# Two banks for turned edges, a shared bank for one-hots, and partition ends through DRAM in a graph attention kernel

### Which function is being tuned?

```python
def mish(x):
    return x * jnp.tanh(jax.nn.softplus(x))
n = nodes.shape[0]                                   # 6250 nodes, 206250 edges, 4 heads of 32
sent = jnp.einsum('ef,fhd->ehd', nodes[senders], Ws_k) + Ws_b
e_att = sent + jnp.einsum('ef,fhd->ehd', edges, We_k) + We_b
recv = jnp.einsum('ef,fhd->ehd', nodes[receivers], Wr_k) + Wr_b
logits = jnp.einsum('ehd,do->eho', mish(e_att + recv), attn_w) + attn_b
seg_max = jax.ops.segment_max(logits, receivers, num_segments=n)
w = jnp.exp(logits - seg_max[receivers])
denom = jax.ops.segment_sum(w, receivers, num_segments=n)
w = w / denom[receivers]
msg = (w * e_att).reshape(e_att.shape[0], N_HEADS * HEAD_DIM)
out_nodes = jax.ops.segment_sum(msg, receivers, num_segments=n)
# the caller: layernorm(x + out_nodes); the receivers come sorted
```

### What was edited?

The turned edges alternate between two PSUM banks, where they had one. The turned one-hots of two groups (8 x 128 columns of bf16) fill one bank, are turned together in even groups, and are copied by one ScalarE instruction; they had two half-used banks and one copy per group. The ends of the partitions are no longer turned by TensorE and copied by ScalarE, but for the last window: SyncE stores `far_ends` and a new VectorE copy, `ends_val`, to DRAM with 8 bytes per packet, and loads them again as 4 rows. `items` stands in SyncE's order right after the load of edges, receivers and receiver indices for the window two later. The sums of the next window's group 1 move from group 6 to group 5.

```diff
-SUM_NEXT = {5: [0], 6: [1], 7: [2, 3]}
+SUM_NEXT = {5: [0, 1], 7: [2, 3]}
...
-        onehotT = sb("onehotT", [P, 2, GT, P])
+        onehotT = sb("onehotT", [P, 2, 2 * GT, P])
...
-        ps_edgeT = ps("ps_edgeT", [P, GT, P])
-        ps_turned = [ps(f"ps_turned{i}", [P, 512]) for i in range(2)]
+        ps_edgeT = [ps(f"ps_edgeT{i}", [P, GT, P]) for i in range(2)]
+        ps_turned = ps("ps_turned", [P, 512])
...
+            def turn_far(w, b):
+
+                wait_apart(sp, prep, w * PREP + PREP, past_sp)
+                sp.dma_start(far_dram.rearrange("h p k -> p h k"), far_ends[:, b, :, :]).then_inc(far_stored, 16)
+
+            def items(w, b):
+
+                wait_apart(sp, far_stored, w * 16 + 16, past_sp)
+                if not isinstance(w, int) or w > 0:
+                    wait_apart(sp, seg, w * SEG, past_sp)
+                sp.dma_start(item_far[:, :, :], far_dram).then_inc(far_landed, 16)
+                wait_apart(sp, ends_ready, w + 1, past_sp)
+                sp.dma_start(val_dram.rearrange("h p k -> p h k"), ends_val[:, :, :]).then_inc(val_stored, 16)
+                wait_apart(sp, val_stored, w * 16 + 16, past_sp)
+                sp.dma_start(item_val[:, :, :], val_dram).then_inc(val_landed, 16)
+                if there(w + 2):
+                    wait_apart(sp, far_landed, w * 16 + 16, past_sp)
+                    turn_far(w + 1, 1 - b)
...
             with sp.Fori(2, W // 2 - 1) as i:
                 load(i * 2, 0, i * (2 * S) - M)
+                items(i * 2 - 2, 0)
                 next_senders(1, i, i * (2 * S) + (S - M))
                 finish(i * 2 - 3, 1)
                 load(i * 2 + 1, 1, i * (2 * S) + (S - M))
+                items(i * 2 - 1, 1)
                 next_senders(0, i + 1, i * (2 * S) + (2 * S - M))
                 finish(i * 2 - 2, 0)
...
-                wait(pe, edgeT_ready, at(w, g) - 1)
+                wait(pe, edgeT_ready, at(w, g) - 2)
...
-                pe.wait_ge(onehot_ready, at(w, g))
-                wait(pe, onehotT_ready, at(w, g) - 2)
-                if ends:
-                    ends(q)
-                for j in range(n):
-                    tr = nc.tensor.transpose(turned(q)[:, j, :], halves(OHv[:, b, a + j, :]), ident_half[:, :])
-                tr.then_inc(onehotT_ps, 1)
+                if g % 2 == 0:
+                    pe.wait_ge(onehot_ready, at(w, g + 1))
+                    wait(pe, onehotT_ready, pair_at(w, g) - 1)
+                    for j in range(2 * n):
+                        tr = nc.tensor.transpose(turned[:, j, :], halves(OHv[:, b, a + j, :]), ident_half[:, :])
+                    tr.then_inc(onehotT_ps, 1)
...
-                act.wait_ge(onehotT_ps, at(w, g))
-                wait(act, z_ps, at(w, g) - 2)
-                if ends:
-                    items(q, ends)
-                nc.scalar.copy(onehotT[:, q, 0:n, :], turned(q)).then_inc(onehotT_ready, 1)
+            def copy_onehotT(w, b, g):
+                act.wait_ge(onehotT_ps, pair_at(w, g))
+                wait(act, z_ps, at(w, g) - 3)
+                nc.scalar.copy(onehotT[:, g // 2 % 2, :, :], turned).then_inc(onehotT_ready, 1)
...
+                if there(w + 1):
+                    dve.wait_ge(seg, base + 3)
+                    nc.vector.tensor_copy(ends_val[:, :, :], row_max[:, :, 0:T:T - 1]).then_inc(ends_ready, 1)
...
             def maxima_over_partitions(w):
                 base = w * SEG + SEG_A
-                dve.wait_ge(items_ready, w * 2 + 1)
+                if there(w + 1):
+                    dve.wait_ge(far_landed, w * 16 + 16)
+                else:
+                    dve.wait_ge(items_ready, 1)
...
-                dve.wait_ge(items_ready, w * 2 + 2)
+                if there(w + 1):
+                    dve.wait_ge(val_landed, w * 16 + 16)
+                else:
+                    dve.wait_ge(items_ready, 2)
```

More of the change, by code:

```diff
@@ L99, in gat_kernel @@
         z_dram = nc.dram_tensor("z_rows", [E, D], F32).ap()
+        far_dram = nc.dram_tensor("far_rows", [H, P, 2], F32).ap()
+        val_dram = nc.dram_tensor("val_rows", [H, P, 2], F32).ap()
         logit_dram = nc.dram_tensor("logit_rows", [E, H], F32).ap()
@@ L121, in gat_kernel @@
         pen_tail = sb("pen_tail", [P, 2, T])
-        far_ends = sb("far_ends", [P, 2, 2, H])
+        far_ends = sb("far_ends", [P, 2, H, 2])
+        ends_val = sb("ends_val", [P, H, 2])
         logit = sb("logit", [P, 2, H, T])
@@ L210, in gat_kernel @@
         ps_ratio = ps("ps_ratio", [P, GT, D])
[L213 to L218, removed]
+        turned = ps_turned[:, :].bitcast(BF16).rearrange("p (t n) -> p t n", n=P)
+        turned_ends = ps_turned[0:H, 0:2 * P]
         def halves(ap):
@@ L288, in gat_kernel @@
         seg = sem("seg")
+        far_stored = sem("far_stored")
+        far_landed = sem("far_landed")
+        ends_ready = sem("ends_ready")
+        val_stored = sem("val_stored")
+        val_landed = sem("val_landed")
         items_ready = sem("items_ready")
@@ L304, in at, with pair_at @@
             return w * NG + g + 1
+        def pair_at(w, g):
+            return w * (NG // 2) + g // 2 + 1
         def wait(eng, s, value):
@@ L397, in gat_kernel @@
         g_logit, g_max, g_tmax, g_newmax, g_shift, g_w, g_sum_w = [col(8 + H * c, H) for c in range(7)]
-        p_edge = ps_edgeT[:, 0, 0:GN]
+        p_edge = ps_edgeT[0][:, 0, 0:GN]
         p_z = ps_z[0][0:GN, 0, :]
         p_dst = ps_z[1][0:GN, 0, 0:GN]
-        p_logit = ps_turned[0][0:GN, :].rearrange("p (h n) -> p h n", n=P)[:, :, 0:GN]
+        p_logit = ps_turned[0:GN, :].rearrange("p (h n) -> p h n", n=P)[:, :, 0:GN]
         p_sum = ps_sum[0:GN, 0:ZC]
@@ L603, in general_dve @@
                 step(V.tensor_scalar(g_out, g_y, mv[0:GN, 0:1], rstd[0:GN, 0:1], ALU.subtract, ALU.mult))
-        xT_ps = [ps_edgeT, ps_ratio]
+        xT_ps = ps_edgeT
         xs_ps = ps_z
@@ L711, in _ @@
             load(2, 0, 2 * S - M)
+            turn_far(0, 0)
+            items(0, 0)
             next_senders(1, 1, 3 * S - M)
             load(3, 1, 3 * S - M)
+            items(1, 1)
             next_senders(0, 2, 4 * S - M)
@@ L723, in _ @@
             load(W - 3, 0, (W - 3) * S - M)
+            items(W - 5, 0)
             next_senders(1, W // 2 - 1, (W - 2) * S - M)
@@ L726, in _ @@
             load(W - 2, 1, (W - 2) * S - M)
+            items(W - 4, 1)
             next_senders(0, W // 2, E - CAP)
@@ L729, in _ @@
             load(W - 1, 0, E - CAP)
+            items(W - 3, 0)
             finish(W - 4, 1)
+            items(W - 2, 1)
             finish(W - 3, 0)
@@ L817, in _ @@
                     pe.wait_ge(x_landed[0], 16)
-                    nc.tensor.transpose(ps_turned[0][:, 0:P], x_in[:, 0, :], ident[:, :]).then_inc(s_first_ps, 1)
+                    nc.tensor.transpose(ps_turned[:, 0:P], x_in[:, 0, :], ident[:, :]).then_inc(s_first_ps, 1)
                 if i == FIRST_XR:
@@ L834, in count_unsorted, with turn @@
                     .then_inc(s_count, 1)
-            def turn(w, b, k, g, ends=None):
+            def turn(w, b, k, g):
                 a, n = GROUPS[g]
@@ L845, in turn @@
                 for j in range(n):
-                    tr = nc.tensor.transpose(ps_edgeT[:, j, :], edge_buf[:, b, a + j, :], ident[:, :])
+                    tr = nc.tensor.transpose(ps_edgeT[q][:, j, :], edge_buf[:, b, a + j, :], ident[:, :])
                 tr.then_inc(edgeT_ps, 1)
-                pe.wait_ge(onehot_ready, at(w, g))
-                wait(pe, onehotT_ready, at(w, g) - 2)
-                if ends:
-                    ends(q)
-                for j in range(n):
-                    tr = nc.tensor.transpose(turned(q)[:, j, :], halves(OHv[:, b, a + j, :]), ident_half[:, :])
-                tr.then_inc(onehotT_ps, 1)
+                if g % 2 == 0:
[4 more added lines that the diff above has]
+                    tr.then_inc(onehotT_ps, 1)
             def turn_senders(g):
@@ L859, in turn_senders @@
                 pe.wait_ge(gath_landed[0][g], 16 * n)
-                pe.wait_ge(edgeT_ready, at(0, g))
+                wait(pe, edgeT_ready, at(0, g) - 1)
                 for j in range(n):
-                    tr = nc.tensor.transpose(ps_edgeT[:, j, :], gath[0][:, a + j, :], ident[:, :])
+                    tr = nc.tensor.transpose(ps_edgeT[(g + 1) % 2][:, j, :], gath[0][:, a + j, :], ident[:, :])
                 tr.then_inc(senders_ps, 1)
@@ L871, in products @@
                 pe.wait_ge(edgeT_ready, at(w, g))
-                pe.wait_ge(onehotT_ready, at(w, g))
+                pe.wait_ge(onehotT_ready, pair_at(w, g))
                 wait(pe, z_ready, at(w, g) - 2)
@@ L882, in products @@
                         nc.tensor.matmul(ps_z[q][:, j, :], sendersT[:, q, j, :], ws_sb[:, :], start=False, stop=False)
-                    mm = nc.tensor.matmul(ps_z[q][:, j, :], onehotT[:, q, j, :], xr_buf[:, b, :],
```

(52 more changed lines are left out.)

### What did one profiled run look like?

The page is one execution under the profiler, slowest core; times in us unless marked ns, Lnnn a source line. Parts: engine busy times, 40 slices in busy tenths (PEclk is TensorE's granted clock), DMA queues, the critical chain, the costliest instruction groups (busy, mean ns, idle before and its releaser), DMA issues.

```text
span 2105.4 us, 46263 instructions
## 1 busy us (share of the span) xinstructions
PE 1702.7 (81%) x13749; PEld 1605.1 (76%) x13749; DVE 1871.4 (89%) x3941; ACT 1743.3 (83%) x3134; POOL 1549.4 (74%) x1640
## 2 busy tenths in 40 slices
PE   5978888788787788788788788878878878878886
PEld 5868878787787788687777777777877777877776
DVE  3789999999899899899899899899989989989997
ACT  2778989888888888888888888888888888888884
POOL 5677777777777777777777777777777777777772
PEclk9989999999899889989989989989989989988998
DMA  8533433434333333433433433433433343343331
GB/s 228 167 113 99 137 105 102 139 98 130 111 98 125 116 98 103 138 98 101 140 98 99 143 98 98 142 99 98 132 109 98 108 133 98 102 139 98 98 102 27
DMA packets 106898, 240.21 MB, mean 114 GB/s; under 512 B 45851, under 2 KB 72603, under 8 KB 99840
## 3 DMA queue, kind: packets, MB, share of 16 engines
q0 software_dynamic: 52224, 107.06, 18.7%
q1 hardware_dynamic: 53516, 132.54, 18.3%
q10 hardware_dynamic: 1128, 0.25, 0.1%
HBM read 229.98 MB, written 9.74 MB: 114 GB/s over the span
## 4 chain that ended last, share of the span: by engine, by line
DVE 30%; POOL 26%; issue 17%; PE 13%; DMA 11%; DVEq 1%; ACT 0%; SPq 0%; POOLq 0%; ACTq 0%
POOL landing L754 26%; DMA landing<-xs_table,src_i 10%; DVE tbuf L1278 6%; DVE tbuf L1269 5%; DVE Z L1262 4%; DVE Z L1346 4%; DVE onehot L1250 4%; PE ps_sum L897 3%; PE ps_z L880 3%; PE ps_z L883 3%; DVE ps_dve L1309 2%; DVE logit L1284 1%; DVE item_pen L1305 1%; DMA x_in<-in_x_dram 1%; DVE ends_max L1320 1%
## 5 line engine op out<-in xcount | busy, mean ns | idle before, releaser
L754 POOL DMA_INDIRECT landing<-xs_table,src_i x1600 | 1518.1, 949 | 498.2 <-issue 461.3
L880 PE MATMUL ps_z<-we_sb,edgeT 128*128 128x128 f32 x3264 | 694.7, 297 | 9.1 <-DVE bad L1208 5.2
L883 PE MATMUL ps_z<-xr_buf,onehotT 128*128 128x128 f32 x3264 | 680.7, 293 | 0.0
L897 PE MATMUL ps_sum<-Z,onehot 128*128 128x132 f32 x3200 | 464.4, 293 | 172.1 <-DVE Z L1346 120.1
L880 PEld LDWEIGHTS ps_z<-we_sb,edgeT 128*128 128x128 f32 x3264 | 546.8, 210 | 10.2 <-DVE bad L1208 5.3
L897 PEld LDWEIGHTS ps_sum<-Z,onehot 128*128 128x128 f32 x3200 | 404.9, 198 | 196.0 <-DVE Z L1346 136.3
L883 PEld LDWEIGHTS ps_z<-xr_buf,onehotT 128*128 128x128 f32 x3264 | 545.4, 210 | 0.0
L1051 ACT ACTIVATE tbuf<-Z 128x512 f32<-128x512 f32 x408 | 259.0, 635 | 221.9 <-DVE Z L1262 221.8
L1262 DVE TENSOR_TENSOR Z<-ps_z,landing 128x512 f32<-128x512 f32 x400 | 272.8, 682 | 112.9 <-DMA landing<-xs_table,src_i 108.8
L846 PE MATMUL ps_edgeT<-ident,landing 128*128 128x128 f32 x1632 | 273.7, 293 | 71.5 <-ACT edgeT L1021 65.9
L1250 DVE TENSOR_TENSOR onehot<-iota_f,ps_dve 128x512 f32<-128x512 f32 x408 | 273.3, 670 | 38.0 <-PE ps_sum L897 38.0
(11 more groups left out here) (131 smaller groups left out, 1113.3 us busy)
## 6 DMA issues: line engine op xcount, KB each, us to landing
landing<-in_edge_attr_dram SPq DMA_DIRECT2D x51, 2048.0 KB
landing<-xs_table,src_i POOLq DMA_INDIRECT x1600
x_in<-in_x_dram SPq DMA_DIRECT2D x51, 64.0 KB
xr_in<-xr_table SPq DMA_DIRECT2D x51, 64.0 KB
out_dram<-y_out SPq DMA_DIRECT2D x51, 64.0 KB
xr_buf<-xr_table SPq DMA_DIRECT2D x50, 64.0 KB
xs_table<-landing SPq DMA_DIRECT2D x2, 896.0 KB
Z<-in_x_dram SPq DMA_DIRECT2D x2, 672.0 KB
```

Of the source, the lines that this page charges most:

```text
L754: nc.gpsimd.indirect_dma_start(gath[b][:, t, :], None, table, bass.IndirectOffsetOnAxis(ap=src_i[:, b, t:t + 1], axis=0))\
L880: nc.tensor.matmul(ps_z[q][:, j, :], edgeT[:, q, j, :], we_sb[:, :], start=True, stop=False)
L883: mm = nc.tensor.matmul(ps_z[q][:, j, :], onehotT[:, q, j, :], xr_buf[:, b, :], start=False, stop=True)
L897: mm = nc.tensor.matmul(sums_of(w)[:, 0:ZC], OHv[:, b, t, :], Zv[:, b, t, :], start=(t == 0), stop=(t == T - 1))
```

### How long did it take before?

| | before |
|---|---|
| median of 3 runs | 2107.19 us (2105.49 to 2109.1) |
| profiled execution | 2107.32 us, span 2105.4 us |
| VectorE busy | 1871.4 us (89%) |
| ScalarE busy | 1743.3 us (83%) |
| TensorE busy | 1702.7 us (81%) |
| GpSimd busy | 1549.4 us (74%) |
| one gather on GpSimd, mean busy | 949 ns, x1600 |
| GpSimd idle ahead of gathers | 498.2 us, 461.3 us of it issue |

### What happened to the run time?

Slower: a run takes 3.8% more time than it did.

The changed kernel takes 2187.4 us (median of 9 runs; the kernel before on the same chip 2106.6 us, median of 10). The ratio is 1.0383, with a 95% interval of 1.036 to 1.0406: 3.8% slower, some 81 us, where 2112 us had been forecast.

What follows compares the result with a forecast made beforehand. The prediction took GpSimd's gather stream to bound the kernel and summed 2107.2 - 5 (removed work) + 10 (round-trip stall) = 2112 us, 8 times in 10 between 2088 and 2160; faster 0.35, within 0.2% 0.15, slower 0.50.

Steps and rivals of the forecast that it cites:

- a perfect change could win little: GpSimd's gathers, about 40.06 us per window with floor 39.6: half a microsecond per window, 24 us over 50 windows, at most.
- the risk: Round trip through DRAM must end before the scan at 1012.99; 1 us later gives 2155 us; slower overall had chance 0.50.
- the store was estimated to be done 1.0 to 3 us after the edge load leaves the DMA engines: Store of the maxima, 512 packets of 8 bytes, done 1.0 to 3 us after the edge load's end at about 1008.2.
- the load of the values was put at 2 us: Load back from DRAM after the store: another 2 us, so the value lands between 1011.2 and 1013.5.
- a stall of 0.2 us per window, 10 us in all: VectorE ahead of the scan: values land in mean at the limit; with SyncE's two issues, 0.2 us stall, 10 us total.
- the moment at which the values were said to be wanted: VectorE's scan at 1012.99 in the kernel before, by which the round trip through DRAM must end.
- 1013.5: Upper bound for the values' landing after store and load, from 1011.2; the scan stands at 1012.99.
- 2155: Kernel time in us forecast if the round trip through DRAM is 1 us later than estimated.
- The 5 us credited to fewer copies and bank waits: Fewer casts and copies on ScalarE, fewer transposes and bank waits on TensorE: gain of 0.1 us per window, 5 us.
- queues behind: Store of the maxima, ready near 1002, waits behind the 2 MB edge load, which fills the DMA until about 1008.2.

### Why was the prediction wrong?

**The main cause.** The changed kernel took 2187.4 us against 2106.6 us because the maxima now travel through DRAM just while the 2 MB edge load for a later window fills the DMA engines. The loop of VectorE, SyncE and this trip then takes about 41 us per window, more than the 40.0 us that GpSimd's gathers need. Two runs that only change the order of SyncE's transfers show it: with the trip ahead of the edge load the kernel took 2119.2 us, 17 us above the kernel before on its chip, and with the edge load issued 6 us or more ahead of the output's store and the trip left in place 2123.3 us, 21 us above. VectorE's wait for the values fell from 136.7 us to 4.0 and 4.7 us. The trip alone, on the old banks, accounts for 51 of the 81 us; most of the other 30 us are waits of the new banks that this longer loop no longer hides.

**What was right.** That a perfect change could win little was right: before, 32 gathers took 40.0 us per window from about the tenth window on, and 30 us less of ScalarE's busy time and 97 us less of TensorE's (part of it the granted clock, 0.945 for 0.907) gained nothing. The round trip was named as the risk, and the lengths of its parts were near: the store was estimated to be done 1.0 to 3 us after the edge load leaves the DMA engines, and took 2.6 us (edge load until about 1022.5, landing at 1025.1); the load of the values was put at 2 us and took 1.8.

**The step that failed: a stall of 0.2 us per window, 10 us in all.** VectorE waited 136.7 us for the values, 2.7 us on average in the 50 windows with a trip, and the distance from one window's scan of the values to the next grew by 1.54 us on average, 77 us over the 50 distances of the run. The mistake was the moment at which the values were said to be wanted. It was taken from a window of the kernel before in which VectorE had just waited 2.8 us for gathers (108.8 us of such waits over the run, none after), and that wait was counted as room that the round trip could use. It is room only where gathers set the pace. VectorE by itself needs 13.5 us from the end of a window to the scan (215.43 to 228.96 us), and the trip takes it to 16.9 us (266.40 to 283.29 us). In the later windows, where gathers had already stretched it to 16.3 us, the mean went to 16.8 us: 0.5 us where 0.2 us was forecast. Two smaller figures do not add up either: with the bounds given the values land by 1013.2 us, not 1013.5, and 1 us more in each of 50 windows on 2112 us gives 2162 us, not 2155.

**Why the wait could not be absorbed.** The edge load is issued behind the store of the window's output, so it starts when VectorE ends a window (`y_out` at 1010.75 us, edge load at 1014.16); the maxima are ready 5.8 us after the same `y_out`, so the trip falls into the edge load; and VectorE needs the trip before it can end the next window. A late VectorE makes a late edge load, and the distance stays. The loop is 16.9 us plus 24.1 us, 41 us, whatever GpSimd does. SyncE's order in the code shows this; the prediction took the start of the edge load as given.

**What was left out: the first windows.** All rows of the prediction came from 1000 to 1200 us, where gathers set 40.0 us. Before, in the second to ninth distances, gathers issued ahead had not run out, and the other engines ran at 37.2 us. The changed kernel lost 332.8 - 299.1 = 34 us in these eight, 42% of the whole; with the trip alone it was 25 us (324.3) and with the banks alone 10 us (308.7).

**The 5 us credited to fewer copies and bank waits were a loss.** Without the round trip the banks, the shared cast and the new order of the sums took 2111.4 us against 2102.1. TensorE turns a pair only once the later group's one-hots exist, and the first windows went from 37.2 to 37.9 us, every third to 40.2. TensorE's long waits there, 377 us, came with a loss of only 9 us, so the length of a wait is no measure of its price. Under the round trip the pairs cost more: with the one-hots turned group by group the kernel was 63 us above the kernel before, where it was 81 us as changed, and with the round trip alone on the old banks it took 2153.6 us, 51 us above.

**Why trip and banks together cost more than their sum.** Alone they cost 51 and 9 us, together 81. VectorE's loop, divided at the end of a window and at the scan of the values, shows where the rest went (means of the second to 47th distances, us, from the profiled execution of each kernel):

| | end of window to scan | scan to end of window | sum |
|---|---|---|---|
| kernel before | 15.79 | 23.78 | 39.57 |
| banks alone | 14.76 | 24.99 | 39.75 |
| trip alone | 16.81 | 23.76 | 40.57 |
| changed kernel | 16.85 | 24.43 | 41.28 |
| changed, one-hots group by group | 17.08 | 23.78 | 40.86 |
| changed, trip ahead of the edge load | 13.75 | 25.98 | 39.73 |
| changed, edge load earlier | 14.51 | 25.27 | 39.79 |

The new banks lengthen the second stretch, as VectorE waits longer for TensorE's sums (38.0 us over the run before, 62.8 us as changed, 37.5 us with the one-hots turned group by group). With the banks alone VectorE then waits less for gathers (44.3 us over the run for 108.8), the first stretch shrinks by nearly as much, and only the first windows lose. Under the trip the first stretch is fixed at 16.8 us, and the 0.65 us more in the second, 30 us over 46 distances, are paid in full.

**What stays open.** With the one-hots turned group by group the second stretch is back at 23.8 us, but the first is 0.3 us longer than with the trip alone; that run has a new wait for the shared bank, 68.6 us, and whether it is the reason was not tried. Of the 17 and 21 us that remain once trip and edge load are parted, the banks explain 9. The other 8 and 12 us lie nearly all ahead of the first scan, which starts at 107.2 us with the banks alone and at 114.9 and 117.5 us in these two runs; VectorE there waits once for each of the two loads of the trip, 5.8 and 7.9 us in sum. The rest of it was not tried.

**The place in the queue was not the mechanism by itself.** The prediction said that the store "queues behind" the edge load. On a queue of its own, issued by ScalarE, it took 9.7 us in place of 7.9, and the kernel 2293.6 us. That fits the Trainium skill, "DMA: Bandwidth & Descriptors", section "Issuing engines are not separate DMA queues": transfers started by any engine run on the same 16 DMA engines and interleave. The same page, section "Queues, rings and completion order", says that a DMA engine goes round the queues it has work for, and drains one packet of typically 9 to 17 descriptors before it switches. By that rule the store on its own queue would wait for packets of the edge load between its own; the traces show the slow store, not the turns.

### What carries over to other kernels?

Before a transfer is put into a loop of engines, look at what big transfer is in flight at that moment and what starts it: if both hang on the same event, a late loop makes both late, no slack opens between them, and here another queue did not help; move the big one, whose data is wanted last. Room in front of a wanted datum has to be measured in a window where the engine that wants it does not wait for something else, and in every stage of the run, as the first windows here ran 7% faster than the rest. Work removed from engines that did not set the period was worth nothing here, and joining two groups into one instruction added a dependence on the later one. A cost that hides behind the bottleneck, 9 us here, comes back (30 us) when a second change closes another loop.

### What did the runs show of the hardware?

A store of 4 KB in 512 packets of 8 bytes from 128 partitions to DRAM took 4.6 us from issue to landing when the 2 MB load was not under way (1015.37 to 1019.95 us with the trip first), 7.9 us behind it on the same queue, and 9.7 us beside it on another.

Where ScalarE issued the load that had to follow the store, it stood still 154.2 us in 48 waits for the landing of the store. And a cast of twice the columns was only 13% cheaper than two (1,012 ns against 2 x 581).
